# Head mixer: the next tile's heads are taken apart before this tile's maxima and shift

**Profile.** One profiled execution on the slowest core, in us unless ns is written; L12 is line 12 of the kernel. 1 busy time (PEld: TensorE's weight loads), 2 busy tenths in 40 slices (PEclk: granted clock), 3 DMA queues, 4 the chain that ended last, 5 costly groups with the idle time before them and its releaser, 6 DMA issues. The chain is left out here.

```text
span 2374.5 us, 33531 instructions
## 1 busy us (share of the span) xinstructions
PE 1985.9 (84%) x10955; PEld 1502.8 (63%) x10955; DVE 1445.8 (61%) x3347; ACT 1149.0 (48%) x3024; POOL 847.5 (36%) x701
## 2 busy tenths in 40 slices
PE   6899999999998589667775599786699999968992
PEld 5688878878876468423224466454478878756771
DVE  3344444444445562798996778645499898973135
ACT  3555655655656552566644401223266666652221
POOL 4533343252330042276661201101255555543202
PEclk8999999999999899698897799886799999988996
DMA  2100010010000410000000140005200000014485
GB/s 93 45 19 28 18 45 27 19 45 27 19 18 1 152 45 10 6 1 1 0 1 23 57 153 2 20 6 220 65 1 1 1 1 2 1 48 185 135 251 169
DMA packets 38687, 116.37 MB, mean 49 GB/s; under 512 B 5698, under 2 KB 6722, under 8 KB 34034
## 3 DMA queue, kind: packets, MB, share of 16 engines
q1 hardware_dynamic: 35956, 105.84, 12.9%
q0 software_dynamic: 2560, 8.39, 1.1%
HBM read 90.62 MB, written 23.59 MB: 48 GB/s over the span
## 5 line engine op out<-in xcount | busy, mean ns | idle before, releaser
L746 DVE TENSOR_TENSOR gqa_out_t_lo<-bank,gqa_out_t_hi 128x256 fp32r<-128x256 f32 x128 | 54.3, 424 | 306.7 <-ACT gqa_out_t_hi L648 306.7
L1262 PE MATMUL bank<-ssm_read_out,ident 128*128 128x512 f32 x256 | 154.6, 695 | 66.5 <-POOL ssm_read_out L1360 55.7
L1360 POOL TENSOR_TENSOR ssm_read_out<-ssm_state,ssm_c_row 128x512 f32<-128x512 f32 x128 | 167.5, 1309 | 95.4 <-DVE ssm_state L1461 91.9
L634 ACT ACTIVATE gqa_scores<-gqa_scores,gqa_denominators 128x128 f32<-128x128 f32 (+1 forms) x256 | 102.6, 448 | 148.8 <-DVE gqa_denominators L738 148.8
L264 PE MATMUL bank<-ident,branch 128*128 128x128 f32 x256 | 56.8, 408 | 126.6 <-ACT branch L239 126.4
L1461 DVE TENSOR_TENSOR_SCAN ssm_state<-ssm_decay,bank 128x512 f32<-128x512 f32 x128 | 155.1, 1212 | 2.3 <-ACT ssm_decay L1344 1.6
L405 POOL TENSOR_TENSOR gqa_q_sq<-gqa_q_t 128x512 f32<-128x512 f32 x64 | 66.7, 1042 | 248.1 <-ACT gqa_q_t L603 245.4
L2367 POOL TENSOR_TENSOR mla_queries_t<-mla_queries_t,mla_rotated 64x256 f32<-64x256 f32 x128 | 92.7, 725 | 165.4 <-DVE mla_rotated L2412 165.4
L264 PEld LDWEIGHTS bank<-ident,branch 128*128 128x128 f32 x256 | 49.4, 216 | 134.2 <-ACT branch L239 123.5
L1262 PEld LDWEIGHTS bank<-ssm_read_out,ident 128*128 128x128 f32 x256 | 44.4, 206 | 142.0 <-POOL ssm_read_out L1360 119.9
L2281 PE MATMUL bank<-mla_w_value_out,mla_out_t 128*128 128x512 f32 x256 | 130.7, 594 | 0.0
(11 more groups left out here) (430 smaller groups left out, 6430.5 us busy)
## 6 DMA issues: line engine op xcount, KB each, us to landing
gqa_weights<-in_Wqkv SPq DMA_DIRECT2D x8, 1536.0 KB, 6.5
gqa_weights<-in_Wo SPq DMA_DIRECT2D x8, 1024.0 KB, 5.0
moe_experts<-in_w SPq DMA_DIRECT2D x16, 512.0 KB, 10.9
moe_by_slot<-mix_zero SPq DMA_DIRECT2D x31, 256.0 KB, 4.6
moe_tile_rows<-moe_by_slot SPq DMA_DIRECT2D x31, 256.0 KB, 3.7
moe_tile_down<-in_down SPq DMA_DIRECT2D x31, 256.0 KB, 3.1
moe_results<-moe_tile_out SPq DMA_DIRECT2D x31, 256.0 KB, 3.4
mla_w_out<-in_w_out SPq DMA_DIRECT2D x4, 1024.0 KB, 6.4
```

Source lines behind the costliest of these rows:

```text
L634: ins = nc.scalar.activation(p, p, ACT.Copy, scale=den[:, u % 3, i:i + 1])
L1262: nc.tensor.matmul(bank[Y + i][:], ident[:], hc[:, u % READS, :], start=(n == 0), stop=(n == STATES - 1)).then_inc(S["y_mm"], 1)
L1360: nc.gpsimd.tensor_tensor(hc[:, u % READS, :], hs[:, u % SCANS, :], c_row[:, (u // 2) % CS, :], ALU.mult).then_inc(S["read"], 1)
```

**Timings so far.**

| what | before |
| --- | --- |
| time, median of 3 runs (lowest to highest) | 2374.55 us (2372.98 to 2376.62) |
| the profiled execution: time / span | 2376.27 us / 2374.5 us |
| busy over the span: PE, DVE, ACT, POOL | 1985.9, 1445.8, 1149.0, 847.5 us |
| mean granted TensorE clock | 0.922 |
| head mixer: first VectorE transpose of heads, first maxima, last probabilities transposed (start) | 1363.12, 1380.09, 1514.02 us |
| VectorE idle before the first maxima, ended by the scores matmuls | 5.76 us |
| last matmul of the head mixer (start, length) | 1532.20, 0.49 us |

**Computes.**

```python
q = (x @ Wq.T + bq).reshape(B, S, H, D)
k = (x @ Wk.T + bk).reshape(B, S, H, D)
v = (x @ Wv.T + bv).reshape(B, S, H, D)
scores = jnp.einsum('bshd,bsgd->bshg', q, k) * inv_sqrt_d
scores = jnp.where(scores > THRESH, scores, -jnp.inf)
attn = jax.nn.softmax(scores, axis=-1)
out = jnp.einsum('bshg,bsgd->bshd', attn, v).reshape(B, S, Hd)
return out @ Wo.T + bo
```

**Modification.** VectorE's instructions keep their kinds, sizes, operands and semaphores. In the loop over tiles, heads(t+1) is issued before shift(t) instead of between shift(t) and mask(t).

```diff
             heads(0)
             for t in range(NT + 1):
-                if t < NT:
-                    shift(t)
                 if t + 1 < NT:
                     heads(t + 1)
                 if t < NT:
+                    shift(t)
                     mask(t)
                 if t >= 1:
                     take_out(t - 1)
```

**Forecast.** TensorE was taken to set the pace in the middle of the head mixer, busy 19.60 of 19.60 us per late tile. Gains of 0.9 us at the start and 2.7 at the end, about 3.5 us, gave 2371.0 us, range 2366.5 to 2374.5.

**Outcome.** New time over old: 1.0041, so close to no change.

The changed kernel takes 2385.35 us (median of 6 runs, 2383.25 to 2386.48) beside 2375.59 us of the kernel before (6 runs, 2372.91 to 2379.24): ratio 1.0041, 95% interval 1.0031 to 1.0052. It is slower by about 9.8 us. The profiled execution took 2384.22 us, its span is 2382.4 us.

A forecast was written before the change was run, and what follows sets the result against it.

The forecast's parts named there:

- the value transposes start when the projection ends, beside the scores matmuls: Head mixer, VectorE: value transposes need only the projection's end and run beside scores matmuls of 1.99 us.
- the two or three early tiles at VectorE's pace give back up to 1.12 us each: Early head mixer tiles: exposed exponential costs up to 1.12 us each, so about 0.9 us reaches late tiles' matmuls.
- 2.7 us are won at the stage's start: Head mixer start, VectorE waiting for TensorE: 1.80 + 1.99 - 1.12, about 2.7 us earlier.
- the late tiles stay at TensorE's pace: Late head mixer tiles: stay at 19.6 us; VectorE's 15.31 plus 1.12 us fits, nothing won or lost.
- another 2.7 us are won at the end: Head mixer end: the last tile's probabilities release the last mixing matmuls, winning another 2.7 us.
- The way to the other side: Head mixer: exposed exponential holds up all tiles, 8 x 1.12 = 9 us added, 2383.5 us; slower by over 0.2%: 0.05.

**Why the prediction was wrong.**

It forecast 2371.0 us (2366.5 to 2374.5); measured were 2385.35 us, beside 2375.59 us before. The main cause is a wait that came to the front with the moved work: VectorE's value transposes wait for TensorE's mixing matmuls, and this wait costs 11.3 us of the head mixer.

- **The step that failed: "the value transposes start when the projection ends, beside the scores matmuls".** The value transposes are the four in heads(t+1) that take the values apart; the mixing matmuls, probabilities times values, read what they write. Inside the loop only those of tile 1 start when the projection ends. There are two buffers for the values' heads, and the transposes of tile t+1 wait for the mixing matmuls of tile t-1, which TensorE issues behind scores(t) and which themselves need the probabilities of tile t-1. The wait was in the code before as well; in the old order the shift stood ahead of it, and VectorE's waits showed none of it. With the values ahead of the shift, VectorE waited for the mixing in six tiles, 12.9 us in all, and everything behind it waited too. With a third values buffer, which takes away this wait and keeps the new order, the head mixer fell from 179.88 to 168.62 us and the kernel from 2385.35 to 2373.32 us, though the exponential stayed as exposed as before; the same buffer in the old order changed nothing (2375.64 beside 2375.36 us). With this wait gone the rest of the forecast holds: the time lies in its range, the scores matmuls of tile 6 end 0.4 us earlier in the stage than before (0.9 forecast), and from there to the probabilities of tile 6 it takes 12.9 us in place of 15.3, 2.4 us won (2.7 forecast).
- **That the two or three early tiles at VectorE's pace give back up to 1.12 us each, and 0.9 of the 2.7 us won at the start reach the late tiles: mis-sized by the missing wait.** Tiles 1, 2 and 3 lost 2.4, 4.5 and 4.3 us, and TensorE's late tiles came 5.8 us later in place of 0.9 earlier. (The 0.9 isn't the sum of its terms either: two tiles at the full 1.12 us leave 0.4 us, three leave none.) In tile 2 the trace has 3.12 us of idle ahead of the value transposes and 1.13 us ahead of the mask, together 4.25 us. In these tiles probabilities, mixing, values, shift, mask and probabilities again form one loop over two engines, 21.0 us a turn in place of 16.5.
- **That 2.7 us are won at the stage's start: right.** The probabilities of tile 0 came 2.45 us earlier. At tile 0 no mixing of an earlier tile was there to wait for.
- **That the late tiles stay at TensorE's pace: right.** A late tile took 19.50 us, PE busy for all of it. VectorE's two new waits, for the mixing and for the exponential, cost nothing there. One reading beside it is not exact: the early tile of 16.50 us has output matmuls in it (0.66 us, from 1416.90 us), only the result matmuls are missing.
- **That another 2.7 us are won at the end: wrong, for the same reason.** From the end of the scores matmuls of tile 6 to the probabilities of tile 6 it took 1504.32 - 1489.00 = 15.3 us before and 1510.85 - 1492.93 = 17.9 us after, 2.6 us more: a mixing of 3.18 us now stands between the scores and the value transposes, the exponential is exposed, and only the query and key transposes (1.8 us) are saved.
- **The way to the other side that it named, an exposed exponential in every tile (VectorE idle while ScalarE takes it), "8 x 1.12 = 9 us" and 2383.5 us, came near the measured time for the wrong reason.** The exponential was exposed in all 8 tiles, 9.0 us of idle, but covering it, with the two channel transposes moved behind the shift, shortened the head mixer by 5.4 us only (5.6 us where the value wait was gone as well), since in the tiles at TensorE's pace it costs nothing. With the exponential covered and the wait left in, the stage was still 3.0 us longer than before; with the wait gone and the exponential exposed it was 2.9 us shorter. The wait decided the sign. With both gone (the exponential in tiles 0 to 6) the kernel took 2368.78 us, ratio 0.9971 (0.9959 to 0.9983) to before, and the stage 162.98 us: the stage could be made 8.5 us shorter, more than the 3.5 us that the prediction looked for.

A part of the wait's price is TensorE's clock. In two early tiles the 64 mixing matmuls took 4.75 and 4.60 us, where those of this kernel's other six tiles took 3.18 us: 3.0 us together, on the path of the loop. The windows of the changed kernel over just these two groups and one late group show the granted clock (columns: length, PE, PEld, DVE, ACT, POOL busy, clock, DMA share, GB/s):

```profile
1411.80:1416.50 4.70, 4.64 (x64) 4.59 (x64) 1.80 (x3) 0.00 (x0) 0.00 (x0) 0.64 0.02 3
1432.80:1437.40 4.60, 4.52 (x64) 4.44 (x64) 1.81 (x3) 0.00 (x0) 0.00 (x0) 0.65 0.02 4
1492.80:1496.00 3.20, 3.20 (x76) 3.05 (x65) 1.58 (x2) 0.00 (x0) 0.00 (x0) 1.00 0.02 5
```

The clock was 0.64 and 0.65 of full, so most of each group ran at the lower level, 1.2 GHz, after TensorE had been idle for 2.83 us, with another 1.36 or 0.97 us of idle just ahead of the scores. With the third buffer both groups took 3.18 us, after 2.53 and 2.12 us of idle. That the 3.0 us are part of the wait's 11.3 is read from these rows; no run took away the lower clock alone. If all 3.0 us are put down to the clock, 8.3 us of the wait's price are left (an estimate from these numbers), still more than the 2.9 us that the new order wins without the wait.

The Trainium skill, page "TensorE: Matmul & The Clock Gate", section "Part 1: The HAM clock gate", says that the throttled clock is the default and that activity releases it, with 1.2 GHz for an idle and 2.4 GHz for a busy engine. The trace agrees as far as it goes: both low stretches follow idle time, and the late group behind a full TensorE has 1.00.

**What to carry to other kernels.**

When work is moved ahead on an engine that executes in order, all its waits move along: list every semaphore that the moved work waits for, not only the inputs that the move is about, and ask for each whether its producer in turn needs work that now stands behind. A wait that never shows in the profile (here the release of a two-deep buffer, met for free because the shift ran first) can become the head of a loop over two engines; a third buffer, or moving only the part that doesn't need the release, keeps the gain. And a measured loss that equals one's favourite price (8 x 1.12 us) isn't explained by it until a run takes that price alone away.

**What the runs showed of the hardware that wasn't expected.**

Matmuls were longer at a lower granted clock after idle stretches of less than 3 us: after 2.83 us of idle 64 mixing matmuls took 4.75 us at a clock of 0.64, while after 2.53 us of idle, in the run with the third buffer, they took 3.18 us at 1.00. The length of the idle before the group does not sort them: with the channel transposes moved back a group took 4.73 us after 2.51 us of idle, and with the third buffer as well one took 3.18 us after 2.83 us. Nor does idle earlier in the step: with the channel transposes moved back TensorE was busy for all of the 12.00 us that came before the 2.83 us of idle, and the group behind them took 4.55 us all the same. What sorts them stays open.
